# Four transformer layers on one core: fills of the padded keys from SyncE, two layout buffers for q and k

### Which function is being tuned?

```python
h = _ln(x) * (1.0 + scale) + shift            # scale, shift: from silu(cond) @ w_ada
qkv = (h @ w_qkv + b_qkv).reshape(B, N, 3, 16, 9).transpose(2, 0, 3, 1, 4)
q, k, v = qkv[0], qkv[1], qkv[2]
attn = softmax(einsum('bhqd,bhkd->bhqk', q, k) * 9 ** -0.5, axis=-1)
x = x + gate * (einsum('bhqk,bhkd->bhqd', attn, v) @ w_proj + b_proj)
# ... then the MLP or the experts; the last layer: U, _ = qr(P); R = expm(A(cond))
x_rot = x + (z @ R - z) @ U.T                 # z = x @ U
```

### What does the change do?

The fills move from ScalarE to SyncE, which takes them and all its later loads from one list sorted by step. `qs_tok` and `ks_tok` get two buffers, and ScalarE makes the copies of the next tile ahead of the evacuations of the last. `k_t` goes from two buffers to one, and its first write in a block waits for the fills of the block before. GpSimd clears `k_pad` at the start of the first qkv stage. Cut to its core:

```diff
+def load_order():
+    todo = [(4 * i - 5, ("w", i)) for i in range(2, VT // WCH)]
+    todo += [(n, ("skew", 8 * i)) for i, n in enumerate((34, 37, 40, 51, 54, 57, 60, 67))]
+    todo += [(clear_of_pads(prepared_at(i - 1) + 2), ("item", i)) for i in range(2, ITEMS)]
+    todo += [(mlp_at_step(m - 2) + 1 if m >= 2 else -1, ("w2", m)) for m in range(1, MLPS)]
+    todo += [(LAST_SLOT[("mods", 1, 1)], ("ada", 2))]
+    todo += [(-0.5, ("pad", grp)) for grp in range(PADS)]
+    todo += [(GSTEPS * (grp - 1) - 1 if grp % G == 0 else GSTEPS * (grp - 2) + 1, ("pad", grp))
+             for grp in range(PADS, BLOCKS * G)]
+    return [what for _, what in sorted(todo, key=lambda x: x[0])]
...
-        qs_tok = sb("qs_tok", [P, NH, 32], F32R)
-        ks_tok = sb("ks_tok", [P, NH, 32], F32R)
+        qs_tok = sb("qs_tok", [P, 2, NH, 32], F32R)
+        ks_tok = sb("ks_tok", [P, 2, NH, 32], F32R)
...
-        k_t = sb("k_t", [P, 2, G, N], F32R)
+        k_t = sb("k_t", [P, G, N], F32R)
...
+            def pad_keys(grp):
+                blk, g = divmod(grp, G)
+                if grp == 0:
+                    sp.wait_ge(s["pads_zeroed"], 1)
+                if grp >= PADS:
+                    sp.wait_ge(s["scores_full"], GSTEPS * (grp - PADS + 1))
+                if g == 0:
+                    for at in KEYS_TURNED[blk]:
+                        sp.wait_ge(d_drained[at % D_BANKS], at // D_BANKS + 1)
+                for j in range(GRP):
+                    rows = slice(32 * j, 32 * j + 32)
+                    sp.dma_start(k_pad[rows, grp % PADS, j, :].bitcast(F32), k_t[rows, g, :].bitcast(F32))\
+                        .then_inc(pad_in[grp % PADS], 16)
...
+            for what in load_order():
+                loads[what[0]](*what[1:])
...
-            pool.memset(k_pad[:, :, :, :].bitcast(F32), 0.0).then_inc(s["pads_zeroed"], 1)
...
             def qkv(blk):
+                if blk == 0:
+                    pool.memset(k_pad[:, :, :, :].bitcast(F32), 0.0).then_inc(s["pads_zeroed"], 1)
...
-                        if seen.n.get("stack_turned", 0):
-                            act.wait_ge(s["stack_turned"], 2 * seen.n.get("stack", 0))
+                        if seen.n.get("stack", 0) >= 2:
+                            act.wait_ge(s["stack_turned"], 2 * seen.n["stack"] - 2)
...
+                    if slot >= 2:
+                        bk, drained, _ = taken[0]
+                        act.wait_ge(s["stack_turned"], seen.next("stack_turned"))
...
+                        if slot == 2 and blk:
+                            for grp in range(G * blk - PADS, G * blk):
+                                act.wait_ge(pad_in[grp % PADS], 16 * GRP * (grp // PADS + 1))
...
-            for grp in range(PADS):
-                pad_keys(grp)
...
-                for grp in pads_at(n):
-                    pad_keys(grp)
```

More of the change, by code:

```diff
@@ L197, in max_tiles, with slots_at, keys_turned, prepared_at @@
     return [divmod(i, GRP) for i in range(at, at + MAX_SHARE[step % GSTEPS])]
-def pads_at(step):
-    at = lambda grp: GSTEPS * (grp - 1) - 1 if grp % G == 0 else GSTEPS * (grp - 2) + 1
-    return [grp for grp in range(PADS, BLOCKS * G) if at(grp) == step]
+def slots_at():
+    first, last = {}, {}
+    steps = [n for n in range(BLOCKS * STEPS) for _ in range(SLOTS[n])]
+    at = 0
+    for st in WOVEN:
+        first[st] = steps[min(at, len(steps) - 1)]
+        at += len(BANKS_OF[st[0]])
+        last[st] = steps[max(at - 1, 0)]
+    return first, last
+FIRST_SLOT, LAST_SLOT = slots_at()
+def keys_turned():
+    at, out = 0, {}
+    for st in HEAD + WOVEN:
+        for slot, banks in enumerate(BANKS_OF[st[0]]):
+            if st[0] == "qkv" and slot >= 2:
+                out.setdefault(st[1], []).append(at + 1)
+            at += banks
+    return out
+KEYS_TURNED = keys_turned()
+def prepared_at(i):
+    if i == 0:
+        return -1
+    if ("prep", i) in FIRST_SLOT:
+        return FIRST_SLOT[("prep", i)]
+    m = [m for m in range(MLPS) if mlp_item(m) == i][0]
+    return mlp_at_step(m - 1)
+def mlp_at_step(m):
+    return [FIRST_SLOT[st] if st in FIRST_SLOT else BLOCKS * STEPS
+            for st in [("mlp", m, b) for b in range(BLOCKS) if m in mlps_of(b)]][0]
+def clear_of_pads(step):
+    return step if step % STEPS < STEPS - GSTEPS - 5 or step % STEPS > STEPS - GSTEPS + 1         else step // STEPS * STEPS + STEPS - GSTEPS + 2
+def load_order():
[8 more added lines that the diff above has]
+    return [what for _, what in sorted(todo, key=lambda x: x[0])]
 class Banks:
@@ L492, in _, with load_skew @@
             load_w2(0)
[L493 to L513, removed]
+            def load_skew(first):
+                if first == 0:
+                    sp.wait_ge(scratch_in, 16)
+                    sp.wait_ge(s["consts_ready"], 1)
+                flat = v_scratch.rearrange("(b t) p -> b (t p)", b=B)
+                off = first * (2 * S - 1 - first) // 2
+                for i in range(first, min(first + 8, S - 1)):
+                    n = S - 1 - i
+                    sp.dma_start(skew[i:i + 1, :, i + 1:S], flat[:, off:off + n].rearrange("(o b) n -> o b n", o=1),
+                                 allow_slow_non_contiguous=(n == 1)).then_inc(skew_in, 16)
+                    off += n
+            loads = {"w": load_w, "item": load_item, "w2": load_w2, "ada": load_ada, "pad": pad_keys,
+                     "skew": load_skew}
+            for what in load_order():
+                loads[what[0]](*what[1:])
             for n in range(2 * B):
@@ L540, in _ @@
                 link(pool.memset(h_tok[:, :, at:at + 1], 1.0))
-            link(pool.memset(qs_tok[:, :, :].bitcast(F32), 0.0))
-            link(pool.memset(ks_tok[:, :, :].bitcast(F32), 0.0))
-            link(pool.memset(ks_tok[:, :, MAXROW:MAXROW + 1].bitcast(F32), 1.0))
-            pool.memset(k_pad[:, :, :, :].bitcast(F32), 0.0).then_inc(s["pads_zeroed"], 1)
+            link(pool.memset(qs_tok[:, :, :, :].bitcast(F32), 0.0))
+            link(pool.memset(ks_tok[:, :, :, :].bitcast(F32), 0.0))
+            link(pool.memset(ks_tok[:, :, :, MAXROW:MAXROW + 1].bitcast(F32), 1.0))
             link(pool.memset(v_aug[:, :, :, :], 1.0))
@@ L624, in qkv @@
                         pool.wait_ge(s["hi_ready"], 3 * seen.next("hi_ready"))
-                        pool.tensor_tensor(qs_tok[:, :, 2 * HD:3 * HD], heads(0), qs_tok[:, :, 0:HD].bitcast(F32),
+                        pool.tensor_tensor(qs_tok[:, t % 2, :, 2 * HD:3 * HD], heads(0),
+                                           qs_tok[:, t % 2, :, 0:HD].bitcast(F32),
                                            ALU.subtract).then_inc(s["stack_ready"], 1)
-                        pool.tensor_tensor(ks_tok[:, :, HD:2 * HD], heads(C), ks_tok[:, :, 0:HD].bitcast(F32),
+                        pool.tensor_tensor(ks_tok[:, t % 2, :, HD:2 * HD], heads(C),
+                                           ks_tok[:, t % 2, :, 0:HD].bitcast(F32),
                                            ALU.subtract).then_inc(s["stack_ready"], 1)
@@ L669, in _ @@
             ring, mring, seen = ring_d(), ring_m(), Tally()
[L671 to L684, removed]
             act.wait_ge(c_in, 48)
@@ L713, in qkv @@
                 copied = []
-                k_written[blk] = []
                 for slot in range(2 + T):
@@ L721, in qkv @@
                             act.activation(qkv_tok[:, 2 * slot + i, :], bk[:, 0:3 * C], ACT.Copy).then_inc(drained, 1)
[L722 to L731, removed]
                     if 1 <= slot <= T:
@@ L735, in qkv @@
                         heads = lambda at: tile[:, at:at + C].rearrange("p (h d) -> p h d", d=HD)
-                        places = lambda to: to[:, :, 0:3 * HD].rearrange("p h (w d) -> p h w d", w=3)
+                        places = lambda to: to[:, t % 2, :, 0:3 * HD].rearrange("p h (w d) -> p h w d", w=3)
                         if blk // B == 1:
@@ L749, in qkv @@
                                 .then_inc(s["hi_ready"], 1)
+                    if slot >= 2:
+                        bk, drained, _ = taken[0]
+                        act.wait_ge(s["stack_turned"], seen.next("stack_turned"))
+                        act.activation(q_t[:, blk % 2, :, (slot - 2) * P:(slot - 1) * P],
+                                       bk[:, :].rearrange("p (g n) -> p g n", g=G), ACT.Copy).then_inc(drained, 1)
+                        bk, drained, _ = taken[1]
+                        act.wait_ge(s["stack_turned"], seen.next("stack_turned"))
+                        if slot == 2 and blk:
+                            for grp in range(G * blk - PADS, G * blk):
+                                act.wait_ge(pad_in[grp % PADS], 16 * GRP * (grp // PADS + 1))
+                        act.activation(k_t[:, :, (slot - 2) * P:(slot - 1) * P],
+                                       bk[:, :].rearrange("p (g n) -> p g n", g=G), ACT.Copy).then_inc(drained, 1)
                     yield
@@ L1305, in max_scores @@
```

(5 more changed lines are left out.)

### What did one profiled run look like?

How to read it: one execution, slowest core, us unless ns; L and a number is a source line. 1 busy time by engine, 2 the same in 40 slices (tenths; PEclk the granted TensorE clock), 3 DMA queues, 4 the chain that set the end, 5 groups by cost and what they waited for, 6 DMA issues and landing times.

```text
span 963.0 us, 11202 instructions
## 1 busy us (share of the span) xinstructions
PE 769.7 (80%) x3571; PEld 441.7 (46%) x3571; DVE 603.2 (63%) x1770; ACT 381.7 (40%) x682; POOL 167.3 (17%) x352
## 2 busy tenths in 40 slices
PE   4577889978989589778677897979886688979836
PEld 1243444346664344456444444535443454446325
DVE  4348887774236968843587767466787565784342
ACT  0130464434433345344244431426443355555611
POOL 7211014121211100232301003021003020011020
PEclk9955899986996679899975875878997987999957
DMA  3110102000210000012100000100001000000000
GB/s 83 52 30 3 33 17 57 22 21 12 62 46 21 1 22 12 12 49 62 33 1 1 23 12 3 40 1 1 22 12 27 17 1 23 12 12 1 13 0 13
DMA packets 22716, 21.24 MB, mean 22 GB/s; under 512 B 4832, under 2 KB 17016, under 8 KB 22659
## 3 DMA queue, kind: packets, MB, share of 16 engines
q1 hardware_dynamic: 18002, 14.22, 5.5%
q10 hardware_dynamic: 4656, 6.31, 2.8%
HBM read 13.62 MB, written 0.61 MB: 15 GB/s over the span
## 4 chain that ended last, share of the span: by engine, by line
PE 55%; DVE 32%; issue 5%; ACT 3%; POOL 2%; DMA 1%; ACTq 1%; SPq 0%; DVEq 0%; POOLq 0%
PE m_bank L1309 10%; DVE row_max L858 9%; PE o_bank L1331 8%; PE s_bank L1292 7%; PE d_bank L1445 6%; PE m_bank L1497 3%; PE d_bank L1392 2%; PE m_bank L1318 2%; DVE h_tok L917 2%; PE d_bank L1436 2%; PE d_bank L1348 1%; PE d_bank L1349 1%; PE d_bank L1437 1%; DVE gram_rows L1099 1%; PE d_bank L1439 1%
## 5 line engine op out<-in xcount | busy, mean ns | idle before, releaser
L696 ACT ACTIVATE probs<-s_bank 128x512 f32<-128x512 f32 x384 | 222.1, 597 | 414.4 <-PE s_bank L1292 396.1
L858 DVE TENSOR_REDUCE row_max<-m_bank 128x1 fp32r<-128x512 f32 x384 | 255.7, 686 | 130.6 <-PE m_bank L1309 124.1
L1309 PE MATMUL m_bank<-k_pad,q_t 128*128 128x512 f32 x348 | 178.0, 525 | 47.7 <-DVE row_max L858 14.2
L1292 PE MATMUL s_bank<-q_t,k_pad 128*128 128x512 f32 x384 | 177.7, 467 | 3.2 <-ACT probs L696 2.3
L1309 PEld LDWEIGHTS m_bank<-k_pad,q_t 128*128 128x128 f32 x348 | 72.9, 214 | 125.9 <-issue 38.2
L1331 PE MATMUL o_bank<-probs,v_aug 128*32 128x512 f32 x768 | 123.8, 722 | 4.1 <-DVE o_tok L876 3.4
L1292 PEld LDWEIGHTS s_bank<-q_t,k_pad 128*128 128x128 f32 x384 | 83.9, 219 | 25.2 <-ACT probs L696 12.6
L1445 PE MATMUL d_bank<-w,g_act 128*128 128x144 f32 (+1 forms) x480 | 61.8, 287 | 8.7 <-issue 8.7
L607 POOL TENSOR_TENSOR h_tok<-h_tok,mod 128x144 f32<-128x144 f32 x48 | 24.4, 508 | 246.1 <-DVE h_tok L917 246.1
L1445 PEld LDWEIGHTS d_bank<-w,g_act 128*128 128x128 f32 (+1 forms) x480 | 59.5, 190 | 14.6 <-ACT g_act L764 13.0
L625 POOL TENSOR_TENSOR qs_tok<-qkv_tok,qs_tok 128x144 fp32r<-128x144 f32 x24 | 11.9, 494 | 190.4 <-ACT ks_tok L747 190.4
(11 more groups left out here) (239 smaller groups left out, 1170.3 us busy)
## 6 DMA issues: line engine op xcount, KB each, us to landing
k_pad<-k_t ACTq DMA_DIRECT2D x96, 64.0 KB, 2.0
raw_a<-in_L_cond_w_dram SPq DMA_DIRECT2D x10, 288.0 KB
w<-in_L_cond_w_dram SPq DMA_DIRECT2D x10, 288.0 KB
w_rows<-in_L_cond_W_dram SPq DMA_DIRECT2D x8, 141.8 KB
raw_d<-in_L_cond_w_dram SPq DMA_DIRECT2D x30, 36.0 KB
x_tok<-in_x_dram SPq DMA_DIRECT2D x2, 288.0 KB, 4.2
raw_a<-in_L_cond_W_fc_dram SPq DMA_DIRECT2D x2, 288.0 KB
w<-in_L_cond_W_fc_dram SPq DMA_DIRECT2D x2, 288.0 KB
```

Of the source, the lines that this page charges most:

```text
L696: act.activation(probs[:, n % PROBS, :], s_banks[n % S_BANKS][:, :], ACT.Exp, scale=HD ** -0.5)\
L858: dve.tensor_reduce(row_max[:, grp % 2, t, MAXROW + 32 * j:MAXROW + 32 * j + 1], bk[:, :], AX.X, ALU.max).then_inc(drained, 1)
L1292: pe.matmul(s_banks[n % S_BANKS][:, :], k_pad[:, grp % PADS, j, kt * P:(kt + 1) * P], q_t[:, par, g, :], start=True, stop=True).then_inc(s ...
L1309: ins = pe.matmul(bk[:, :], q_t[:, par, g, t * P:(t + 1) * P], k_pad[:, grp % PADS, j, :], start=True, stop=True)
```

### How long did it take before?

| | us |
|---|---|
| time, median of two runs | 957.22 |
| the profiled execution | 964.68 |
| its span | 963.0 |
| PE busy | 769.7 (80%) |
| DVE busy | 603.2 (63%) |
| ACT busy | 381.7 (40%) |
| POOL busy | 167.3 (17%) |
| chain that ended last: PE, DVE, issue, ACT | 55%, 32%, 5%, 3% |

### What did the forecast say?

One chain was taken to bound the head, TensorE the long middle. From 957 us, 3 for the clearing, 6 for overlapping head tiles and 10 for the middle's waits were subtracted, giving 938 us, range 926 to 950.

### Faster or slower?

The edit saved 1.8% of the run time.

The changed kernel takes 945.54 us (median of 11 runs, 940.88 to 950.51). The kernel before took 964.23 us in the runs beside it (median of 10, 954.29 to 968.19). The ratio is 0.9821, with a 95% interval of 0.9778 to 0.9865: 1.8% faster, some 17 us. A second measurement gave 0.9793 (0.9730 to 0.9857).

The account below looks back on a forecast made before the run.

Parts of the forecast that it names:

- The total: Whole kernel: 957 - 3 - 6 - 10 = 938 us, range 926 to 950; faster by over 2% given 0.48.
- The clearing off the front of the head: Start of the head: VectorE's first operation no longer waits beside GpSimd's padded-key clearing; about 4 us go, counted as 3 net.
- a second stall where the clearing went: Before the first q/k layout work: VectorE could stall again while splitting h, so about 4 us was cut to 3.
- Tiles of q and k overlapping in the head: Head: two layout buffers let the next tile's copies and subtraction pass under transposes; 4.60 us becomes about 2.3, saving some 6.
- The steps: Long middle, paced by TensorE: fewer waits for subtraction and fills, and a ScalarE without 96 issues, together 10 us.
- some lateness of a ScalarE freed of 96 issues: Long middle: without 96 issues (59 us), ScalarE sheds some lateness showing only as other waits; part of the 10 us.
- The fills on SyncE: Long middle: SyncE's earlier fills remove most of 2.7 us of TensorE waits, and ScalarE loses 96 issues of 612 ns.
- The rival that would have made it slower: SyncE's list: a blocked weight load delays some ten fills by 3 us each, about 978 us; slower by over 2%: 0.03.

### Why was the prediction right in size and partly wrong in its reasons?

The main cause of the gain is that ScalarE's layout copies for the next tile of q and k no longer stand behind the evacuations of the last tile. With this order and two layout buffers, and nothing else of the change, the ratio was 0.9827 (0.9783 to 0.9870), where the whole change gave 0.9821 (0.9778 to 0.9865). With the order alone and one layout buffer it was 0.9878 (0.9818 to 0.9938). Between the two profiles, the whole change gained 10.2 us in the head and 9.3 us in two groups of 16 steps late in the kernel; all the rest adds up to -0.2 us.

- **The total.** 938 us were forecast from 957.22, a ratio of 0.980; 945.54 were measured beside 964.23 for the kernel before. The time lies in the range of 926 to 950, and the gain of 17 us is close to the 19 forecast. The kernel before was itself 7 us slower in these runs than the 957.22 us from which the forecast counts. That the sum fits as well as it does is partly luck, since the largest of its terms came about in another way (the steps, below).
- **The clearing off the front of the head: 3 us forecast, 4.3 in the profile.** VectorE's first operation ended at 11.38 us, with the GpSimd clearing beside it, and now ends at 7.11. The forecast took off something for a second stall where the clearing went; that step was wrong: where the clearing stands now, VectorE's split of the normed input into two parts takes 0.69 us inside it, as it took without. The clearing moved alone gave 0.9939 (0.9907 to 0.9970). The Trainium skill (SBUF — State Buffer, "SBUF: two separate sides") says that GpSimd and VectorE lock a shared pair of ports for a whole instruction, when VectorE runs in a two-port mode, or has two SBUF inputs while GpSimd reads SBUF. The trace agrees: the 128x2 operation from SBUF to SBUF took 5.61 us beside two clearings, and neither the split with one input in PSUM nor the QR's operation with its SBUF inputs (0.21 us) was held by a clearing, which reads nothing.
- **Tiles of q and k overlapping in the head: 6 us forecast, 6.0 in the profile.** Transposes of the fourth tile ended at 63.32 us and end at 53.09, 10.2 us earlier, of which 4.3 are the clearing's. A tile of 128 tokens takes 2.76 us in place of 4.60; 2.3 were forecast. Of the 2.76 us, 1.90 are transposes and 0.86 two matmuls of the QR, which the forecast had not named. With the order alone and one layout buffer a tile took 4.18 us, so here the second buffer counts.
- **The steps: 10 us forecast, about 9 in the profile, but the terms were wrong, so the match is luck.** The forecast counted waits: most of the 8 us in which TensorE waited for GpSimd's subtraction in the layout of q and k, most of 2.7 us for fills of the padded keys, and some lateness of a ScalarE freed of 96 issues. The wait for the subtraction fell only from some 8.5 to 5.2 us outside the head. The gain sits instead in two groups of 16 steps, at the end of the q/k/v stage of the last two blocks: 65.01 us before, 55.75 after. There TensorE was busy 57.59 us before and 49.92 after on the same matmuls: before, a wait of 1.40 us left it busy 1.60 of 3.00 us, its granted clock fell from 1.00 to 0.50, and the next 6 us of work ran at that. With the old order of ScalarE put back in those two blocks alone, and everything else of the change kept, the two groups took 64.94 us. With the new order alone, on the kernel before and with one layout buffer, they took 57.09 us, and with the second buffer too 57.20. The wait alone does not settle what the clock does: a wait of 0.8 us in the first of these groups was followed by 3 us at 0.54 in one kernel and by no fall in another. The forecast had no term for the clock. The Trainium skill (TensorE: Matmul & The Clock Gate, Part 1: The HAM clock gate) says that TensorE's clock is halved unless the engine has lately been busy. The trace agrees: 0.50 after the window that was busy 1.60 of 3.00 us, 1.00 after the one that was busy 2.58.
- **The fills on SyncE: nothing, where most of 2.7 us and a share of the issues' 59 us had been counted.** The fills and the list alone gave 0.9980 (0.9952 to 1.0008). The waits for fills did go, and two late groups became 1.2 us shorter or more each. But three groups in the stretch of the experts, with the fills from SyncE and the weight loads in the new order, became 5.9 us longer. TensorE was busy 5.4 us longer there on the same matmuls (114.65 for 109.24), at granted clocks of 0.77, 0.86 and 0.90 in place of 0.85, 0.94 and 0.93. GpSimd also waited longer for weights in the last of them, 45.3 us in place of 13.2, but the length does not follow this: in the changed kernel it waited 30.5 us, and the three groups were as long. The forecast had found nothing in the list that would hold work back, and here too it had no term for the clock.
- **The rival that would have made it slower**, fills held up behind weight loads, did not happen: TensorE's view of waits after has no wait for a fill.

What stays open: what lowers the clock in those three groups, the fills from SyncE or the order of the loads, since no kernel was run with the one and without the other; and why many other groups vary by some microseconds from kernel to kernel in ways that no part of the change explains (the third of the 24 groups took 26.60 us after the change and 32.25 us with an edit that acts only in the last two blocks). Of the 18.8 us that the profile with two layout buffers and the new order alone gained, 8.6 lie in such groups.

### What carries over to other kernels?

Where an in-order engine both prepares the next tile and evacuates the last, put the preparation first: here the order alone brought 7.9 of the 9.3 us in the two late groups. A second buffer showed its worth only in the head, where a tile took 2.76 us with it and 4.18 us with the order alone. Price a short wait of TensorE by what the granted clock does behind it, not by its own length: waits 1.0 us shorter in each of two groups were worth 9.3 us together. An engine's issues that cost it 59 us brought no measurable gain when they moved, together with the new order of the loads: that engine was busy only 40% of the span, and three groups became 5.9 us longer.

### What did the runs show of the hardware that was not expected?

- TensorE's granted clock repeats in some places and not in others. The changed kernel, profiled twice, gave 29.96 and 29.94 us, and 25.79 and 25.81 us, for the two late groups, and kernels with the old order there gave 33.94 to 34.16 and 30.82 to 30.99. But over twelve executions of the changed kernel the mean granted clock went from 0.842 to 0.882.
- An earlier start can be lost again in longer matmuls: with the clearing moved alone the work was ready 5.2 us earlier, but the last q/k/v matmuls of the head then took 0.36 us each in place of 0.20, and 1.6 us of it was lost.
- The granted clock in the rows did not always fit the durations: with the layout buffers alone it reads 1.00 throughout the head's transposes, which took 1.90 us per tile, as they did at 0.50 after the change. It also reads 1.00 in both kernels over the q/k/v matmuls of 0.36 and 0.20 us.
